# State-space rows: which engine takes the convolution and the turned product from the preparation bank

### Which function is being tuned?

```python
u = conv_general_dilated(xp, conv_w, feature_group_count=d) + conv_b   # 4 taps
x_dbl = einsum('bld,ed->ble', u, xproj_w)
dt, Bm, Cm = x_dbl[..., :r], x_dbl[..., r:r + n], x_dbl[..., r + n:]
delta = softplus(einsum('blr,dr->bld', dt, dtproj_w) + dtproj_b)
A = -exp(A_log)
deltaA = exp(delta[..., None] * A)                                     # n = 16 states
deltaBu = delta[..., None] * Bm[:, :, None, :] * u[..., None]
h[t] = deltaA[t] * h[t - 1] + deltaBu[t];  y[t] = sum_n h[t] * Cm[t]
out = y + u * D_skip
```

### What does the change do?

In the rows, VectorE instead of ScalarE takes "cv" (with the bias) and "du" from the bank: those of (n, 1) behind the first scan of step n + 1, those of (n, 0) behind the third scan of step n. That is 12 of either kind. The pieces for row 0, made ahead of the rows, stay on ScalarE, and so do all other kinds. In the plan of row 0 the last two convolutions move from (12, 1) and (14, 1) to (12, 0) and (12, 1).

```diff
--- before.py
+++ after.py
@@ -1342,8 +1342,8 @@
     FIRST_PLAN = {(0, 1): [("cv", 1, 0)], (1, 1): [("cv", 1, 1)], (2, 1): [("cv", 1, 2)], (3, 1): [("cv", 1, 3)],
                   (4, 1): [("dt", 1, 0)], (5, 1): [("dl", 1, 0)], (6, 1): [("dl", 1, 1)], (7, 1): [("dl", 1, 2)],
                   (8, 1): [("dl", 1, 3)], (9, 1): [("bc", 1, 0)], (10, 0): [("bt", 1, 0)], (10, 1): [("cv", 2, 0)],
-                  (11, 1): [("cv", 2, 1)], (12, 1): [("cv", 2, 2)], (13, 0): [("du", 1, 0)], (13, 1): [("du", 1, 1)],
-                  (14, 0): [("du", 1, 2)], (14, 1): [("du", 1, 3), ("cv", 2, 3)]}
+                  (11, 1): [("cv", 2, 1)], (12, 0): [("cv", 2, 2)], (12, 1): [("cv", 2, 3)], (13, 0): [("du", 1, 0)], (13, 1): [("du", 1, 1)],
+                  (14, 0): [("du", 1, 2)], (14, 1): [("du", 1, 3)]}
 
     SUMMED = 7
     FRONT = {4: [("cv", 0, 0)], 5: [("cv", 0, 1)], 6: [("cv", 0, 2)], 7: [("cv", 0, 3)], 8: [("dt", 0, 0)],
@@ -1357,6 +1357,8 @@
     order = [use for t in range(TT) for use in FRONT.get(t, [])]
     order += [use for b in range(NB) for n in range(NS) for late in range(2) for use in planned(b, n, late)]
     use_no = {use: i for i, use in enumerate(order)}
+
+    BY_VECTOR = ("cv", "du")
     FILLS = 3
 
     SCALED = 2
@@ -1702,7 +1704,8 @@
                                                  scale=bT[b % 2][:, tt, n:n + 1])
                         ins.then_inc(v_bd, 1)
                         for use in planned(b, n - 1, 0):
-                            take(*use)
+                            if use[0] not in BY_VECTOR:
+                                take(*use)
                         if n == 0:
                             act.wait_ge(v_dl, ZERO + b + 1)
                         if m >= 2:
@@ -1781,6 +1785,15 @@
                     dve.wait_ge(v_dl, ZERO + b + 1)
                     dve.tensor_tensor(du[:], delta[b % 2][:], u[b], ALU.mult).then_inc(v_du, 1)
 
+                def prepared(kind, b, i):
+                    dve.wait_ge(v_w, ZERO + use_no[kind, b, i] + 1)
+                    if kind == "cv":
+                        dve.tensor_scalar(u[b][:, i, :], ps_w[:], cvec[:, 0, i:i + 1], None, ALU.add).then_inc(v_wf, 1)
+                    else:
+                        if i == 0 and b >= 2:
+                            dve.wait_ge(v_f, ZERO + (b - 1) * NS * NC)
+                        dve.tensor_copy(duT[b % 2][:, i, :], ps_w[:]).then_inc(v_wf, 1)
+
                 def row(b):
                     for n in range(NS):
                         m = b * NS + n
@@ -1792,6 +1805,10 @@
                             dve.wait_ge(v_f, ZERO + k + 1)
                             dve.tensor_tensor_scan(h[m % 2][:, c, :], dA[m % 2][:, c, :], ps_d[k % FILLS][:], 0.0,
                                                    ALU.mult, ALU.add).then_inc(v_h, 1)
+                            if c % 2 == 0:
+                                for kind, row_no, i in planned(b, n if c else n - 1, int(c == 0)):
+                                    if kind in BY_VECTOR:
+                                        prepared(kind, row_no, i)
                         if n == 1 and b:
                             take(b - 1)
```

### Where does the old version spend its time?

The page is one execution under the profiler, slowest core; times in us unless marked ns, Lnnn a source line. Parts: engine busy times, 40 slices in busy tenths (PEclk is TensorE's granted clock), DMA queues, the critical chain, the costliest instruction groups (busy, mean ns, idle before and its releaser), DMA issues. The chain is left out here.

```text
span 2484.6 us, 33949 instructions
## 1 busy us (share of the span) xinstructions
PE 2081.1 (84%) x11594; PEld 1163.9 (47%) x11595; DVE 1667.8 (67%) x2203; ACT 1066.7 (43%) x2030; POOL 578.9 (23%) x398
## 2 busy tenths in 40 slices
PE   0579898984999969999989999977999989598872
PEld 0245454542463435555545555554555556243331
DVE  8699999992143118878878881137656879457865
ACT  1266666663120013434434432115968889333220
POOL 0000000000112711010020000075767889200000
PEclk9989999987999989999999999987989999799886
DMA  2513030302101535463273221174111111401001
GB/s 98 199 43 136 27 136 26 120 31 101 43 1 55 205 110 183 144 217 116 91 250 101 93 93 59 55 255 116 40 32 39 49 44 53 132 0 34 17 0 34
DMA packets 115048, 222.37 MB, mean 89 GB/s; under 512 B 11760, under 2 KB 28656, under 8 KB 114928
## 3 DMA queue, kind: packets, MB, share of 16 engines
q1 hardware_dynamic: 95216, 152.58, 18.5%
q0 software_dynamic: 19712, 68.17, 7.9%
HBM read 140.89 MB, written 79.82 MB: 89 GB/s over the span
## 5 line engine op out<-in xcount | busy, mean ns | idle before, releaser
L1793 DVE TENSOR_TENSOR_SCAN v_h<-v_dA,bank 128x512 f32<-128x512 f32 x256 | 293.7, 1203 | 102.9 <-PE bank L1580 73.7
L1484 POOL TENSOR_TENSOR v_hC<-v_h,v_c 128x1024 f32<-128x1024 f32 x128 | 300.1, 2368 | 90.2 <-DVE v_h L1793 58.0
L1200 PE MATMUL bank<-wg,xgT 128*128 x640 | 213.1, 477 | 30.5 <-DMA wd<-in_WdT 30.5
L1221 PE MATMUL bank<-wd,hT 128*128 (+1 forms) x480 | 221.2, 596 | 9.2 <-DVE hT L1295 9.1
L1206 PE MATMUL bank<-wu,xgT 128*128 x640 | 202.8, 460 | 0.0
L1200 PEld LDWEIGHTS bank<-wg,xgT 128*128 128x128 f32 x640 | 125.5, 197 | 125.5 <-issue 77.3
L1711 ACT ACTIVATE v_dA<-v_delta,v_A 128x512 f32<-128x512 f32 x256 | 163.5, 712 | 0.7
L1257 ACT ACTIVATE xgT<-bank 128x512 f32<-128x512 f32 x80 | 47.8, 597 | 233.3 <-PE bank L1193 233.3
L655 ACT ACTIVATE prob<-bank,nmax 128x128 f32<-128x128 f32 (+3 forms) x256 | 131.5, 530 | 38.4 <-DVE nmax L731 38.3
L1206 PEld LDWEIGHTS bank<-wu,xgT 128*128 128x128 f32 x640 | 115.9, 191 | 51.3 <-issue 0.5
L169 POOL TENSOR_TENSOR wka_p<-wka_eu,wka_f 128x512 f32<-128x512 f32 x28 | 37.2, 1330 | 435.1 <-ACT wka_eu L164 435.1
(11 more groups left out here) (331 smaller groups left out, 4170.7 us busy)
## 6 DMA issues: line engine op xcount, KB each, us to landing
Xe_scratch<-zeros SPq DMA_DIRECT2D x16, 1280.0 KB, 11.6
xg<-Xe_scratch SPq DMA_DIRECT2D x80, 256.0 KB, 2.8
Ye_scratch<-ys SPq DMA_DIRECT2D x80, 256.0 KB, 2.0
v_c<-C_scratch SPq DMA_DIRECT2D x64, 256.0 KB, 3.2
wg<-in_WgT POOLq DMA_DIRECT2D x16, 704.0 KB, 6.1
wu<-in_WuT POOLq DMA_DIRECT2D x16, 704.0 KB, 7.1
wkb_f<-in_f SPq DMA_DIRECT2D x32, 256.0 KB, 2.8
wd<-in_WdT POOLq DMA_DIRECT2D x16, 512.0 KB, 7.4
```

Source lines behind the costliest of these rows:

```text
L1200: mm = pe.matmul(ps_g[p][:, 0:I], xgT[p][:, c, :], wg[:, bass.ds(par * GW + c * I, I)], start=c == 0, stop=c == NC - 1)
L1221: mm = pe.matmul(ps_y[:], hT[p][0:w, j, :], wd[0:w, bass.ds(par * DW + j * C, C)], start=j == 0, stop=j == len(IJ) - 1)
L1484: pool.tensor_tensor(hC[m % 2][:, two, :], h[m % 2][:, two, :], ring[m % RING][:].rearrange("p (o t) -> p o t", o=1).to_broadcast([P, 2, T ...
L1793: dve.tensor_tensor_scan(h[m % 2][:, c, :], dA[m % 2][:, c, :], ps_d[k % FILLS][:], 0.0, ALU.mult, ALU.add).then_inc(v_h, 1)
```

### How long did it take before?

| | |
|---|---|
| time, median of 3 runs | 2484.63 us (2482.67 to 2487.57) |
| profiled execution: time, span | 2486.15 us, 2484.6 us |
| busy over the span | TensorE 84%, VectorE 67%, ScalarE 43%, GpSimd 23% |
| scans of the rows (L1793), first to last start | 1722.8 to 2124.4 us of the span |
| granted TensorE clock, whole span | 0.928 |

### What happened to the run time?

Run time stayed within half a per cent, up by 0.24%.

The kernel became a little slower: 2489.73 us median (14 runs, 2485.86 to 2501.87) against 2485.35 us (14 runs, 2478.87 to 2488.88). The ratio is 1.0024, with a 95% interval of 1.0015 to 1.0034, which is 4 to 8 us. The time lies just inside the upper edge of the forecast range (2470 to 2490 us), but a gain of some 4 us had been forecast.

A forecast was written before the change was run, and what follows sets the result against it. The prediction took TensorE to set the pace in rows 0 and 1, its 23 us idle being the ceiling. 6 us regained against 2 us lost gave about 4 us less: 2480.5 us, range 2470 to 2490 us.

The forecast's parts named there:

- I count half of these 12.5 us as regained: Product steps: half of TensorE's waits, 2.9 us before L1545 and 9.6 us for ScalarE's scaled tiles, regained: 6 us.
- 2 us lost: In the rows, VectorE delays some scans, and with them GpSimd's products and the h buffers: 2 us lost.
- The rival that the forecast named: Product steps and row 2: VectorE becomes the limit, half of 24 pieces cost 8 us (2492 us); over 0.2% slower: 0.14.
- the convolutions cost nothing: Convolutions in the rows: VectorE's extra 0.68 us falls where it would soon wait for a fill; expected effect nothing.
- bringing two convolutions forward in row 0 keeps TensorE's work the same: Row 0's plan: moving two convolutions earlier leaves TensorE's work unchanged; no size given.

### Why was the prediction wrong in direction, and what was right?

**The main cause of the loss is that VectorE took over the 12 turned products** (delta * u, copied out of the single PSUM bank through which all prepared pieces pass). With ScalarE taking them again and all else of the change kept, the kernel took 2482.3 us instead of 2489.7 us, ratios to the kernel before of 0.9986 (0.9975 to 0.9998) and 1.0024 (1.0015 to 1.0034). With only the products on VectorE, beside the new plan, it took 2489.0 us. The steps that hold them show it directly: in row 1 the three steps from the first product on took 14.37 us before, 16.71 us after and 14.36 us with the products put back, all at the full clock.

**The failed step: "I count half of these 12.5 us as regained".** The forecast took TensorE's 2.9 us in front of the product's transposes and its 9.6 us in front of the scaled tiles as the price of a busy ScalarE in the product steps, and counted 6 us of it back. Hardly any of it was there to regain. Of the 2.9 us, 2.2 us lay ahead of the rows, in pieces that stay on ScalarE; the forecast said that some of it did and still halved the whole. Of the 9.6 us for scaled tiles, 9.0 us are four waits (0.97, 1.50, 1.48 and 5.05 us), none of which lies in a product step; the longest stands right behind the logarithm, where ScalarE spends 1.28 us on a table load, 1.91 us on the function, then makes the tiles. The change left all four as they were: 0.97, 1.50, 1.48 and 5.04 us. In front of the product's transposes it put 5.5 us of waits for VectorE. A total over the stage says nothing about which step a wait stands in; the places of the waits in the trace before show that the change could touch nearly none of them.

**The second mis-sized term: "2 us lost" to delayed scans.** By the steps it was 5.7 us: 2.1 us in row 0, 2.3 us in row 1 and 1.3 us in row 2. The forecast gave no working for this term. VectorE sat idle for 103 us in front of the scans over all rows, but in the product steps there was no such room: before the change VectorE was busy for 13.7 of 14.4 us in those of row 1. By the times the term is larger still, 7 to 10 us: 2489.0 us with the products on VectorE against 2481.3 us with them on ScalarE, both with the new plan and the convolutions on ScalarE, is 7.7 us, and the ratios of the whole change and of the one with the products put back, 1.0024 and 0.9986, are 9.4 us apart.

**The rival that the forecast named was the right one.** It said that in the product steps VectorE takes over the limit and a piece between two scans delays the chain in full. It was given as 2492 us, by way of 8 us for half of the 24 pieces; in effect the 12 products are that half. Two mechanisms share the loss of row 1. With the first product of a step taken one scan earlier, the three steps fell from 16.71 to 15.80 us: 0.9 us had been the late handover of the single bank (TensorE waited 1.16 us at a turn where it had waited nothing). With these copies then halved, from 0.67 to 0.40 us, they fell to 14.74 us, by as much as the copies were shorter: the rest, 1.4 us, goes with the time of the copies on VectorE. That halved kernel was still 5.8 us slower (2488.1 against 2482.3 us) than the one with the products on ScalarE, of which these steps show 1.2 us; so the two mechanisms are shown for the steps, and not for the whole of the time.

**Right, as far as the runs resolve it: the convolutions cost nothing.** VectorE's piece takes 0.73 us against ScalarE's 0.69 us, but in the steps that hold them the length stayed within 0.08 us. Twelve of them on VectorE alone gave 2484.82 us, ratio 1.0005 (0.9994 to 1.0017). A gain does not show either.

**Wrong: "bringing two convolutions forward in row 0 keeps TensorE's work the same".** The work is the same, the waits are not. Before, one convolution followed a product in the same place, and TensorE waited 2.27 us until ScalarE had emptied the bank behind its exponentials. The new plan alone, on ScalarE, took 2481.3 us, ratio 0.9982 (0.9967 to 0.9997); its last four steps of row 0 took 31.2 instead of 35.1 us, with the low clock covering 10.2 instead of 13.7 us of them, so part of that may be the clock. So the whole change is a gain of some 4 us from the plan and a loss of 7 to 10 us from the products' engine.

**What stays open.** By the steps with products, 5.7 us lost and 3.9 us gained leave 1.8 us; the rows of the two profiled executions differ by 3.5 us, and the measured ratio says 4 to 8 us. Between the first two numbers stands mostly the granted clock: it was low in step 2 of rows 1 and 2 after (7.08 us each) and not before (5.66 and 5.65 us), which is 2.9 us, and low for less long after in steps 13 and 14 of row 1 and step 6 of row 2. The single executions of the other kernels show both lengths of step 2, so whether products on VectorE make the low clock cost more on the whole can't be said from them. That could be the part of the 7 to 10 us that the steps do not show; no run here tests it.

### What carries over to other kernels?

Room on an engine counts only in the step where the work is put: read its busy share over just those steps, at the point in its instruction order where the piece would go. VectorE, idle a quarter of the stage, was 95% busy exactly there. Where one bank passes many pieces in a fixed order, count also how long a piece waits to be taken, since the next one waits as long; putting two pieces in one place, behind an engine that takes them late, cost 2.3 us once. A single profiled execution can miss a difference that the medians show, here 5.8 us. And test the parts of a change singly: here the reordering alone was worth keeping, and the change of engine that came with it cost more than it brought.

### What did the runs show of the hardware?

The granted clock of TensorE moved a single step by 1.4 us, more than the change did in any one step of rows 1 and 2 (1.1 us). Step 2 of rows 1 to 3 begins with TensorE waiting 2.0 to 2.6 us for VectorE, and then has 64 small matmuls in a row. In the kernel before, row 2 (line, operation, and the wait in front):

```profile
1966.80 1.15 PE L1594 MATMUL bank<-v_hC,v_eye 32*32 32x512 f32 x32 [2.01 <-DVE X L1778]
...
1967.68 1.47 PE L1601 MATMUL bank<-v_R,v_ddiag 32*32 32x512 f32 x32
```

and in the kernel after, the same place and the same wait:

```profile
1967.70 1.52 PE L1596 MATMUL bank<-v_hC,v_eye 32*32 32x512 f32 x32 [2.01 <-DVE X L1782]
...
1968.79 2.37 PE L1603 MATMUL bank<-v_R,v_ddiag 32*32 32x512 f32 x32
```

In eight profiled executions of this and the other kernels the step took 5.65 or 5.66 us or, where the low clock fell on it, 6.98 to 7.25 us and once 8.05 us, with the same instructions. The Trainium skill, page "TensorE: Matmul & The Clock Gate", section "Part 1: The HAM clock gate", says that the gate sets the clock by how busy TensorE has been recently, at one of two ratios; the traces agree as far as they go, as every granted clock in the rows of these eight executions is either 1.0 or 0.5 of full speed (2.4 or 1.2 GHz).

From PSUM, VectorE's plain copy of 128x512 took 0.67 us and its addition of a per-partition value 0.73 us, ScalarE's copies of the same bank 0.58 to 0.59 us and its addition of the bias 0.69 us. Between two scans a copy added about 0.60 us to VectorE's chain, as the next scan starts before the copy's end is recorded.
